# A graph layer on one core: the gathers of a row's own words ahead of the counting of its other edges, with a new order in each slot

### What does this kernel compute?

```python
def layer(x, adj, W):                       # x: 4096 x 256 float32, adj: 4096 x 4096 int32, W: 256 x 256
    Wh = x @ W.T
    norms = jnp.linalg.norm(Wh, axis=1, keepdims=True)
    sim = Wh @ Wh.T / (norms * norms.T + 1e-8)
    mask = (adj > 0) | jnp.eye(4096, dtype=bool)
    alpha = jax.nn.softmax(jnp.where(mask, sim, -jnp.inf), axis=1)
    return _layernorm(x + alpha @ Wh, axis=-1)
# adj is drawn with probability 0.000488281: about two ones in a row of 4096
```

### What was edited?

The indices of the two own chunks get instructions of their own (`own_sh`, `own_i0`, `own_li`, `own_J`), which do not depend on ranking and counting. GpSimd issues their two gathers in slot t + 5, behind `own_J`, and the gather of the compact chunk in slot t + 6, behind `J`; that one counts on a semaphore of its own, `compacted`. The products of the own chunks run two slots ahead of the compact one, which has its own semaphore and scratch tile; `junk` now lies in `WT`. Packing and finding move into the slot in which a tile is compared, the lists of a batch begin one slot earlier, and VectorE, TensorE and ScalarE each have a new order in the slot: `compare` comes ahead of `find` on VectorE, and the packing last on TensorE.

```diff
@@ -43,15 +43,18 @@
-AFTER = {"pack": 1, "find": 1, "gather": 6, "product": 7, "dot": 8, "exp": 8, "mask": 9, "spread": 10, "sum": 11,
-         "total": 11, "square": 12, "moments": 12, "var": 13, "shift": 14, "out": 15}
+AFTER = {"pack": 0, "find": 0, "gather": 5, "compact": 6, "product": 7, "dot": 6, "norm": 7, "last": 8, "mask": 8,
+         "exp": 8, "one_hot": 10, "one_hot_v": 9, "spread": 10, "sum": 11, "total": 11, "square": 11, "moments": 12,
+         "var": 12, "log": 13, "shift": 14, "out": 15}
 
 OC_V = 14
 
+
 LISTS = [
-    [[], ["p0"], ["r1", "mn"], ["p1", "sm"], ["r2", "d0", "p2", "d1"], ["r3", "lt"], ["v16", "v32"], ["rank"], ["code"], []],
-    [[], ["offc", "end"], ["ge"], ["R"], [], [], ["einf", "s1"], ["hit"], ["hk"], ["red", "sh", "i0"]],
-    [["li", "J"], [], [], [], [], [], [], [], [], []],
+    [[], [], [], [], [], [], [], [], ["mn", "sm"], ["p0", "r1", "d0", "d1", "p1"]],
+    [["r2"], [], ["own_sh", "own_i0", "p2"], ["r3", "lt", "own_li"], ["v16", "v32"], ["own_J", "rank"], ["code"],
+     ["offc", "end"], [], ["ge"]],
+    [["R"], [], [], [], ["einf", "s1"], [], ["hit", "hk"], ["red", "sh", "i0", "li", "J"], [], []],
 ]
 LIST_OPS = [op for part in LISTS for group in part for op in group]
 
@@ -96,7 +99,7 @@
 
     def batches(s, slot):
 
-        return [b for b in range(NB) if last[b] + 1 + slot == s]
+        return [b for b in range(NB) if last[b] + slot == s]
 
...
         G = sb("G", [P, GR, CH, ROW])
-        junk = sb("junk", [P, 2, D])
+        junk = WT
+        junk_c = sb("junk_c", [P, D])
...
+        compacted = [sem(f"compacted{i}") for i in range(GR)]
+        last_s = sem("last_s")
...
+            def gather(t, c, landed):
+
+                pool.indirect_dma_start(
+                    out=G[:, t % GR, c, :], out_offset=None, in_=wh_rows,
+                    in_offset=bass.IndirectOffsetOnAxis(ap=J[:, t, c:c + 1].bitcast(U32), axis=0),
+                    bounds_check=N - 1, oob_is_err=False).then_inc(landed, 16)
+
             for s in range(SLOTS):
-                for t in [t for t in tiles(s, "spread") if t < OC_V]:
+                for t in tiles(s, "gather"):
+                    wait(pool, list_s, listed(batch_of[t], "own_J"))
+                    wait(pool, out_done, t - GR + 1)
+                    for c in range(DIRECT):
+                        gather(t, c, gathered[t % GR])
+                for t in tiles(s, "compact"):
+                    b = batch_of[t]
+                    wait(pool, list_s, listed(b, "J"))
+                    if t == BATCHES[b][0] and b + 2 < NB:
+                        norms(b + 2)
+                    gather(t, DIRECT, compacted[t % GR])
+                for t in [t for t in tiles(s, "one_hot") if t < OC_V]:
                     wait(pool, exp_s, t // 2 + 1)
                     wait(pool, list_s, listed(batch_of[t], "einf"))
                     wait(pool, out_done, t - 1)
                     pool.tensor_scalar(Oc[:, t % 2, :], row1_no[:], einf[:, t, E_ROW:E_ROW + 1], we[:, t, 2:3],
                                        ALU.is_equal, ALU.mult).then_inc(o_ready, 1)
-                for t in tiles(s, "gather"):
-                    b, g = batch_of[t], t % GR
-                    wait(pool, list_s, listed(b, "J"))
-                    if t == BATCHES[b][0] and b + 2 < NB:
-                        norms(b + 2)
-                    wait(pool, out_done, t - GR + 1)
-                    for c in range(CH):
-                        pool.indirect_dma_start(
-                            out=G[:, g, c, :], out_offset=None, in_=wh_rows,
-                            in_offset=bass.IndirectOffsetOnAxis(ap=J[:, t, c:c + 1].bitcast(U32), axis=0),
-                            bounds_check=N - 1, oob_is_err=False).then_inc(gathered[g], 16)
 
...
                     project(t)
+                for b in batches(s, 2):
+                    offsets(b)
+                sums(s)
+                for t in tiles(s, "product"):
+                    b = batch_of[t]
+                    j = t - BATCHES[b][0]
+                    wait(pe, list_s, listed(b, "R"))
+                    wait(pe, last_s, t - 1)
+                    pe.matmul(a_ps[t % 2][:, 0:D], R[:, b % 3, j, :], Wh[:, t, 0:D], start=True, stop=True).then_inc(a_done, 1)
+                for t in turned(s):
+                    rowed(t)
+                for b in batches(s, 2):
+                    select(b)
                 for t in tiles(s, "pack"):
                     if t == 0:
                         pe.wait_ge(const_done, 2)
@@ -479,19 +505,6 @@
                         pe.matmul(pack_ps[t % 2][:, 0:WORDS], bit_w[:, q, :], mask[:, t % 2, q * WORDS:q * WORDS + WORDS],
                                   start=q == 0, stop=False)
                     pe.matmul(pack_ps[t % 2][:, 0:WORDS], ones_b[:], bias_rows[:], start=False, stop=True).then_inc(packed, 1)
-                for b in batches(s, 1):
-                    offsets(b)
-                sums(s)
-                for t in tiles(s, "product"):
-                    b = batch_of[t]
-                    j = t - BATCHES[b][0]
-                    wait(pe, list_s, listed(b, "R"))
-                    wait(pe, dot_s, 3 * (t - 1))
-                    pe.matmul(a_ps[t % 2][:, 0:D], R[:, b % 3, j, :], Wh[:, t, 0:D], start=True, stop=True).then_inc(a_done, 1)
-                for b in batches(s, 1):
-                    select(b)
-                for t in turned(s):
-                    rowed(t)
...
-                for t in tiles(s, "square"):
-                    wait(act, u_s, t + 1)
-                    act.activation(dsq[:, t:t + 1], out_ps[t % 2][:, D:D + 1], ACT.Square, scale=LN_EPS ** 0.5).then_inc(dsq_s, 1)
...
-                for t in tiles(s, "out"):
-                    wait(act, shift_s, t // 2 + 1)
-                    act.activation(X[:, t, :], X[:, t, :], ACT.Identity, scale=rstd[:, t:t + 1],
-                                   bias=nm[:, t:t + 1]).then_inc(yo_ready, 1)
...
-                for t in pairs(s, "var"):
+                for t in pairs(s, "log"):
                     wait(act, var_s, t // 2 + 1)
                     act.activation(lnv[:, t:t + 2], ve[:, t:t + 2], ACT.Ln).then_inc(ln_s, 1)
                     wait(act, ln_s, t // 2 + 1)
                     act.activation(rstd[:, t:t + 2], lnv[:, t:t + 2], ACT.Exp, scale=-0.5).then_inc(rstd_s, 1)
+                for t in tiles(s, "out"):
+                    wait(act, shift_s, t // 2 + 1)
+                    act.activation(X[:, t, :], X[:, t, :], ACT.Identity, scale=rstd[:, t:t + 1],
+                                   bias=nm[:, t:t + 1]).then_inc(yo_ready, 1)
+                for t in tiles(s, "square"):
+                    wait(act, u_s, t + 1)
+                    act.activation(dsq[:, t:t + 1], out_ps[t % 2][:, D:D + 1], ACT.Square, scale=LN_EPS ** 0.5).then_inc(dsq_s, 1)
...
+
+                own_c, edge_c = slice(0, DIRECT), slice(DIRECT, CH)
+
+                def shifted(c):
+                    done(dve.tensor_scalar(key_e[:, 0:nb, c], Kd[:, t0:t1, c].bitcast(I32), 23, None, ALU.logical_shift_right))
+
+                def whole(c):
+                    done(dve.tensor_copy(key_i[:, 0:nb, c], Kd[:, t0:t1, c]))
+
+                def labelled(c):
+                    done(dve.tensor_scalar(key_l[:, 0:nb, c], key_i[:, 0:nb, c], 255, EXP_SHIFT, ALU.bitwise_and, ALU.bitwise_or))
+
+                def indexed(c):
+                    done(dve.scalar_tensor_tensor(out=J[:, t0:t1, c], in0=key_e[:, 0:nb, c], scalar=256.0,
+                                                  in1=key_l[:, 0:nb, c], op0=ALU.mult, op1=ALU.add))
+
...
+                if op == "own_sh":
+                    after("d1")
+                    shifted(own_c)
+                if op == "own_i0":
+                    whole(own_c)
+                if op == "own_li":
+                    after("own_i0")
+                    labelled(own_c)
+                if op == "own_J":
+                    after("own_li")
+                    indexed(own_c)
                 if op == "sh":
...
@@ -809,14 +850,20 @@
 
             def product(t, c):
 
-                own = Wh[:, t, 0:D] if c < DIRECT else a_ps[t % 2][:, 0:D]
                 if c == 0:
-                    wait(dve, gathered[t % GR], 48 * (t // GR + 1))
-                if c == DIRECT:
-                    wait(dve, a_done, t + 1)
-                wait(dve, dot_s, 3 * t + c - 1)
-                dve.tensor_tensor_reduce(junk[:, (3 * t + c) % 2, :], G[:, t % GR, c, 0:D], own, 1.0, 0.0, ALU.mult, ALU.add,
+                    wait(dve, gathered[t % GR], 16 * DIRECT * (t // GR + 1))
+                wait(dve, wh_done, T)
+                wait(dve, dot_s, DIRECT * (t - 1) + c + 1)
+                dve.tensor_tensor_reduce(junk[:, c, :], G[:, t % GR, c, 0:D], Wh[:, t, 0:D], 1.0, 0.0, ALU.mult, ALU.add,
                                          dot[:, t, c:c + 1]).then_inc(dot_s, 1)
+
+            def compact_product(t):
+
```

(94 more changed lines are left out.)

### What did one profiled run look like?

The page is one execution under the profiler, slowest core; times in us unless marked ns, Lnnn a source line. Parts: engine busy times, 40 slices in busy tenths (PEclk is TensorE's granted clock), DMA queues, the critical chain, the costliest instruction groups (busy, mean ns, idle before and its releaser), DMA issues.

```text
span 257.6 us, 4392 instructions
## 1 busy us (share of the span) xinstructions
PE 193.1 (75%) x1140; PEld 156.6 (61%) x1140; DVE 181.5 (70%) x849; ACT 177.1 (69%) x359; POOL 134.6 (52%) x159
## 2 busy tenths in 40 slices
PE   0999994577856894898789888677577799589650
PEld 0888883446645773786577677555466578467440
DVE  5345453276369648986797898699469879999851
ACT  1367987553971949497969977767777787457671
POOL 7910001000773778478838887871875078777100
PEclk9999999657997999999999999999999899999995
DMA  7999999999999999999999999999999633344321
GB/s 267 430 440 385 426 433 421 439 425 440 425 406 409 411 413 409 409 418 408 402 421 416 417 420 415 407 421 417 416 406 424 251 125 90 79 117 116 86 85 64
DMA packets 15291, 88.94 MB, mean 345 GB/s; under 512 B 3315, under 2 KB 7555, under 8 KB 10144
## 3 DMA queue, kind: packets, MB, share of 16 engines
q1 hardware_dynamic: 9936, 75.76, 71.5%
q0 software_dynamic: 5184, 12.86, 14.3%
q10 hardware_dynamic: 144, 0.02, 0.0%
HBM read 84.26 MB, written 8.42 MB: 360 GB/s over the span
## 4 chain that ended last, share of the span: by engine, by line
DMA 45%; issue 17%; DVE 12%; POOL 11%; PE 8%; ACT 3%; SPq 1%; POOLq 1%; DVEq 0%
DMA adjb<-in_adj 32%; DMA G<-wh_rows,J 14%; POOL G L409 9%; PE pack_ps L479 4%; ACT mask L561 2%; DVE junk L818 2%; DVE info L686 1%; DVE X L858 1%; PE out_ps L456 1%; POOL Oc L400 1%; DVE mask L808 1%; DVE R L773 1%; SPq L307 1%; PE out_ps L454 1%; PE info_bank L443 1%
## 5 line engine op out<-in xcount | busy, mean ns | idle before, releaser
L409 POOL DMA_INDIRECT G<-wh_rows,J x96 | 105.4, 1098 | 29.6 <-issue 27.3
L561 ACT ACTIVATE mask<-adjb,neg_half 128x1536 bf16<-128x1536 int32 x64 | 97.4, 1565 | 23.2 <-DMA adjb<-in_adj 23.0
L479 PE MATMUL pack_ps<-mask,bit_w 128*128 128x256 bf16 x512 | 67.5, 290 | 29.7 <-ACT mask L561 22.1
L479 PEld LDWEIGHTS pack_ps<-mask,bit_w 128*128 128x128 bf16 x512 | 51.2, 104 | 44.8 <-ACT mask L561 28.0
L425 PE MATMUL out_ps<-WT,X 128*128 128x256 f32 x128 | 29.5, 393 | 6.4 <-DMA X<-in_turned_x 6.4
L818 DVE CUSTOM_DVE_ANT_0 junk<-G,Wh 128x256 f32<-128x256 f32 x64 | 25.7, 421 | 11.8 <-DMA G<-wh_rows,J 11.7
L456 PE MATMUL out_ps<-G,dg 128*128 128x257 f32 x128 | 33.0, 380 | 0.0
L425 PEld LDWEIGHTS out_ps<-WT,X 128*128 128x128 f32 x128 | 24.7, 197 | 10.4 <-issue 6.3
L686 DVE MAX8 info<-pack_ps 128x8 f32<-128x128 f32 x64 | 15.8, 288 | 19.7 <-PE pack_ps L481 19.6
L456 PEld LDWEIGHTS out_ps<-G,dg 128*128 128x128 f32 x128 | 24.4, 190 | 3.4
L658 DVE COPY Wh<-out_ps 128x256 f32<-128x256 f32 x32 | 13.6, 424 | 16.1 <-PE out_ps L425 16.1
(11 more groups left out here) (102 smaller groups left out, 291.9 us busy)
## 6 DMA issues: line engine op xcount, KB each, us to landing
adjb<-in_adj SPq DMA_DIRECT2D x32, 2048.0 KB, 18.8
wh_rows<-Wh POOLq DMA_DIRECT2D x4, 1032.0 KB, 13.2
X<-in_turned_x SPq DMA_DIRECT2D x4, 1024.0 KB, 8.0
out<-X SPq DMA_DIRECT2D x32, 128.0 KB, 2.7
G<-wh_rows,J POOLq DMA_INDIRECT x96, 7.6
WT<-in_turned_w SPq DMA_DIRECT2D x1, 256.0 KB, 2.9
adj_d<-in_adj_own ACTq DMA_DIRECT2D x1, 16.0 KB, 3.1
```

The costliest lines, as they stand in the source:

```text
L409: pool.indirect_dma_start(out=G[:, g, c, :], out_offset=None, in_=wh_rows, in_offset=bass.IndirectOffsetOnAxis(ap=J[:, t, c:c + 1].bitcast ...
L479: pe.matmul(pack_ps[t % 2][:, 0:WORDS], bit_w[:, q, :], mask[:, t % 2, q * WORDS:q * WORDS + WORDS], start=q == 0, stop=False)
L561: part = act.activation(mask[:, t % 2, lo:lo + QA // 2], adjb[:, t % NA, lo:lo + QA // 2], ACT.Sign, bias=neg_half[:, 0:1])
```

### What were the times without the change?

| | before |
|---|---|
| device time, median (range) | 259.14 us (258.88 to 259.84) |
| profiled execution: its own time, and its span | 259.42 us, 257.6 us |
| mean granted TensorE clock | 0.948 |
| PE busy | 193.1 us (75%) |
| VectorE (DVE) busy | 181.5 us (70%) |
| ScalarE (ACT) busy | 177.1 us (69%) |
| GpSimd (POOL) busy | 134.6 us (52%) |
| moved by DMA | 88.94 MB |
| chain of waits: gathers `G` in flight, gathers on GpSimd | 14%, 9% of the span |

### Did it help?

Change in run time: +0.54%.

The changed kernel takes 260.67 us (median of 20 executions, 258.78 to 261.83) where the kernel before took 259.14 us: 1.0054 times as long, with a 95% interval of 1.0039 to 1.0069. It is half a per cent slower, where about 2% faster was forecast. (A ratio in this document stands with its 95% interval and is not the quotient of the two medians.)

What follows compares the result with a forecast made beforehand. Transfers were taken to bound the kernel until the last adjacency block lands, then GpSimd's gather queue to set the end. Terms 5.2 + 1 - 1.3, about 5 us less, gave 254.5 us, range 249 to 262.

Steps and rivals of the forecast that it cites:

- the gathers behind the load as what sets the end: Behind the last load: GpSimd's gather queue sets the end; about four gathers move into its pause, 5.2 us less.
- The cost of the split: Four added index instructions a batch take time; counted only within a slower pace of 5.4 us a block instead of 5.1.
- its rival: In the load: compare, packing, finding and lists in turn make 32 blocks 10 us longer, 264 us; slower 0.24.
- One slot less up to the words and the last index: At the end: finding words in their own block's slot, and one slot less to the last index, bring about 1 us.
- gathers that move ahead of the last block: In the transfer-saturated load: four moved gathers of 132 KB each lengthen it by 1.3 us.

### Why was the prediction wrong?

The forecast was 254.5 us, about 5 us less; it became 260.67 us, 1.5 us more. The main cause: the gain that the forecast rested on does not exist, since GpSimd's queue of gathers does not set the end of this kernel, while the price of the change, added work for VectorE and a load that ends later, is real. Below, the drain is the stretch from the first compare of the last block of `adj` to the end of the span.

**The step that failed: the gathers behind the load as what sets the end.** The prediction took the queue of gathers for the path and counted 5.2 us for four that move into GpSimd's pause. They did move: GpSimd's busy time in the drain went from 21.56 to 16.18 us, and its last gather started 1.9 us earlier. It was worth nothing: the final reduction, which was to follow that gather's landing, started 0.7 us later, at 252.84 us. With eight gathers left out of the tail of the kernel before, 9.8 us of GpSimd, the last gather started 7.4 us earlier and the time stayed at 258.92 us beside 258.84 us. The trace of before had the sign for it: VectorE was busy for 36.09 of the last 45.70 us and waited for a gather once, for 1.04 us. The chain of waits led through the gathers all the same: it names what released an instruction last, and not what an earlier release would bring.

**What the drain does follow is VectorE's work.** With narrower products in the tail of the changed kernel, which take 4.6 us from VectorE and nothing from the gathers, the time fell from 260.67 to 258.40 us and the last block was compared at the same moment. So about half of that work came back. TensorE has a part as well: in the changed kernel the chain of waits lies on it from 224.39 to 233.08 us, with a granted clock of 0.64 from 224 to 228 us. How large this part is was not tested.

**The cost of the split was named and put too low.** The prediction put nothing for it in its sum; it mentioned the four added index instructions per batch in its rival only, as a matter of the rate of blocks in the load. Added alone to the kernel before, the 36 instructions made it 0.65% slower (interval 0.38 to 0.91%), 261.28 us against 259.20 us, with the load ending as before and the drain 48.0 us instead of 45.7 us in single profiles. Some of that goes with TensorE's clock, which was 0.57 from 224 to 228 us there and 1.00 in the kernel before; among executions at a mean granted clock of 0.95 and more 0.6 to 1.0 us of it were left. The shift of four numbers a partition took 0.17 us there, and that of all six, in the kernel before, 0.17 us as well. The Trainium skill, "VectorE: DVE Perf Modes", section "The TRN2 errata — SBUF-src ops pay a fixed extra latency per instruction", says that small tiles pay a fixed cost with each instruction; the 0.17 us for either size agree with it. How much the 36 instructions cost in the new order was not measured alone.

**One slot less up to the words and the last index: near the size forecast by luck.** The forecast was 1 us. The drain went from 45.7 to 44.5 us, 1.2 us, but with the cost of the split in it, and with a fall of the clock that the trace of the kernel before does not have. With the split and that fall in both, the new order has a drain about 3 us shorter (44.5 against 47.4 us with the early gathers, 44.9 against 48.0 us without). Which part of the order does it was not separated: the run with packing and finding a slot later took 295.49 us because its indices came too late.

**The load: right sign, too small.** The prediction had 1.3 us for gathers that move ahead of the last block (at 0.42 MB/us, which it wrote as GB/us), and put nothing in its sum for the new order. (VectorE, which it had at some three quarters in the load, was busy for 145.37 of 211.90 us, 69%.) The last block is compared 2.2 us later, and 1.8 us of that are there when its load is issued, at 192.19 us instead of 190.38 us. The gathers' part holds: they delay the compare by 0.9 to 1.3 us, and 16 gathers left out of the load brought it 3.94 us earlier, 0.25 us each. The new order added 1.1 to 1.5 us, in single profiles; why it does is not settled. Holding back the last three gathers ahead of that compare brought the compare to 213.83 us, 0.3 us of the 2.2. The rival that the prediction named, a load 10 us longer at the pace of VectorE's slots, had the right side, but 2.2 us were seen of its ten.

So the sum is, in spans, nothing for the gathers in the drain, 1.2 us less in the drain and 2.2 us more in the load: 1.0 us more, as measured (257.6 and 258.6 us).

### What carries over to other kernels?

Before a queue is shortened, ask of the engine that consumes its results how long it waited for them in that stretch: here that was 1.04 us, and taking 10 us off a nearly unbroken queue brought nothing. In a drain in which one engine is busy for four fifths of the time, look at its work first: here ten more small instructions, 1.5 us of work, came with a drain 2.3 us longer, and 4.6 us of work taken away brought 2.3 us. A small instruction split into two cost about twice, at 0.17 us each. Before the tails of two single traces are compared, their granted clocks there have to be: a fall of the clock came with a wait of 1.6 us here. Leaving the suspected work out of the tail (eight gathers left out, no change) is the quickest way to see whether it counts.

### What did the runs show of the hardware?

The load does not end at its full rate. From 200 to 212 us, where the last two blocks of `adj` land or are still under way, the DMA engines' mean busy share was 0.50 before and 0.55 after, against 0.98 from 0 to 211.90 us in the kernel before. The load of the last block had been issued at 190.38 us before and at 192.19 us after. This speaks for blocks that wait for the slowest of their transfers and not for the rate of all; no run shows it. Windows of the kernel before and then after:

```profile
200.00:212.00 12.00, 9.68 (x56) 7.02 (x54) 9.82 (x55) 9.43 (x18) 4.71 (x5) 0.86 0.50 190
```

```profile
200.00:212.00 12.00, 9.13 (x59) 7.33 (x58) 11.79 (x65) 8.86 (x16) 7.55 (x9) 0.98 0.55 206
```

VectorE can also lose time to TensorE's clock. With the index instructions added, TensorE stood idle for 3.32 us, its granted clock over the four microseconds behind was 0.57, mostly the lower of its two levels (1.2 GHz), and four matmuls took 1.92 us, behind which VectorE waited 1.61 us; in the kernel before, after 2.83 us of idle time, it was 1.00 (2.4 GHz) and the same four took 1.03 us. In the changed kernel it was 0.64 in that stretch. That the added work on VectorE brought the fall is not shown, and the length of the idle time alone does not decide it: with eight gathers left out, and no work added, the clock fell after 2.42 us. The Trainium skill, "TensorE: Matmul & The Clock Gate", section "Part 1: The HAM clock gate", tells of the same two levels and that the lower one follows on idleness; the two rates of the matmuls here agree with it, 1.92 against 1.03 us.
